# A graph network kernel: looking up each edge column on its own, with one wait each, in place of five at a time

## The chip, the cores and the metric

The kernel runs on one core of a Trainium2 chip. The metric is the device time of one execution in microseconds. Four compute engines work beside each other: TensorE (PE in the profile), VectorE (DVE), ScalarE (ACT) and GpSimd (POOL). SyncE (SP) issues loads and stores. Engines tell each other of finished work by semaphores, and a transfer (DMA) counts its semaphore up when it has landed.

## The reference, cut to what matters

Four graph layers run over 1250 nodes of 768 features and 20000 edges, each behind a layer norm and with a residual. The change lies in the second, a relational graph convolution with 34 edge types:

```
seg  = edge_type * n + dst
agg  = segment_sum(x[src], seg, 34 * n)          # 20000 edges
cnt  = segment_sum(ones, seg, 34 * n)
mean = agg / max(cnt, 1)                         # per relation and node
h1   = einsum('rni,rio->no', mean, W_rel) + x @ W_root + b_rgcn
xw   = h1 @ W_gcn
out  = segment_sum(xw[src] * norm, dst, n) + xw * dinv**2 + b_gcn
```

The other three layers (two graph convolutions in one, an attention layer, one graph convolution) stand before and behind it and are untouched.

## The kernel before, in words

The kernel does not form `agg`. For each relation it lists the source nodes that occur in it, gathers their feature rows in chunks of 128 rows, and multiplies each chunk by the relation's weights. The products ("messages", 128 rows of 768) are stored to a table in HBM, and every edge later picks its row from there with its weight 1/cnt. This gives a relation stage with 34 relations and some 136 chunks, and a message stage behind it, in which the products by `W_root` are added too.

In the relation stage each engine has its own program, written out by hand, and semaphores set the order:

- GpSimd keeps a ring of four row tiles (`x_ring`, `RING` = 4) full. For chunk c + 3 it loads the number of its slot list (`chunk_pos`), copies the list's 128 node numbers into a column of the tile `stage` (L670) and issues an indirect DMA that gathers the rows (L674, `R.got`). It may do so only when DVE has copied chunk c - 1 out of the same ring tile (`R.copied`, DVE's L1413). Then it waits for the rows of chunk c + 2 and tells DVE (`R.ready`).
- Beside that GpSimd looks up, for every column of 128 edges, two numbers per edge: where its message will stand (`slot_table`) and its weight (`inv_table`). Both are indirect DMAs of four bytes per edge (L685, `R.col_got`). Their keys stand in `keys` (in the tile `table`), are copied to `stage` (`take_keys`, L680) and the found numbers are copied back to the same columns (`keep`, L690). There are 157 columns. `PER` = 5 columns go with each round of four chunks, and what is left over in a short loop behind it (L727), one at a time. Nobody but the message stage reads the results.
- DVE copies a chunk's rows to `rows` (L1413), TensorE transposes them (L1503, 6 per chunk) and multiplies (L1512, 36 matmuls per chunk); ScalarE and DVE split each transposed tile into a high and a low part (L955, L1417), ScalarE writes the products out (`rel_out`), SyncE stores them. SyncE also loads each relation's weights (L543), two halves a relation, as soon as the landing tile is free; ScalarE and DVE split these too (L944, L1425).

At the end of the stage GpSimd waits for all gathers, all kept columns and DVE's last copy, and counts up `R.stored`. DVE's and SyncE's parts of the message stage wait for that. Then GpSimd gathers messages (L759, L763), four columns at a time.

## Time and profile before

| | |
|---|---|
| median of 3 runs | 2737.91 us (2733.82 to 2741.12) |
| the profiled execution | 2733.82 us, span 2732.2 us |
| TensorE busy, of the span | 2346.3 us, 86% |
| DVE busy | 1542.0 us, 56% |
| ScalarE busy | 1072.0 us, 39% |
| GpSimd busy | 947.3 us, 35% |
| relation stage, by the timeline | about 640 to 1597 us |
| message stage behind it | from about 1600 us |

A busy share over the whole span is a mean over stages with different limits. In the timeline a row gives the start in us from the span's start, the time of the instruction in us, the engine, the line of the kernel, the operation, and in brackets how long the engine had been idle before and what ended that. Waits on semaphores are no rows: they show as idle time before the next instruction. An indirect DMA's time on GpSimd is the issue, not the transfer.

### The profile page before, as it was taken

What the parts mean: (1) busy time and instruction counts of PE and PEld (TensorE: products, weight loads), DVE (VectorE), ACT (ScalarE), POOL (GpSimd) and SP (SyncE); (2) the same over time, 40 slices, a digit from 0 to 9 for tenths busy, and PEclk for the clock granted to TensorE, in tenths of its full rate; (3) what the DMA queues carried; (4) which work ended last, traced back from release to release, by engine and by line L of the source; (5) the groups of instructions that cost most, each with busy time, mean ns of one, the idle gap of its engine ahead of it and who ended that gap; (6) DMA issues with size and microseconds to landing.
All of it is one profiled execution on the core that took longest, in us unless ns stands there. A gap on an engine that the chain in (4) does not pass through costs nothing.

```text
span 2732.2 us, 49629 instructions
## 1 busy us (share of the span) xinstructions
PE 2346.3 (86%) x13014; PEld 2195.1 (80%) x13015; DVE 1542.0 (56%) x2626; ACT 1072.0 (39%) x1833; POOL 947.3 (35%) x1171
## 2 busy tenths in 40 slices
PE   3677757886999999999999977688788879978799
PEld 1355757886999999999999965567688879978799
DVE  6655585465444444444444456777546776677634
ACT  3212312323444443444444445555332355355421
POOL 4676100105555555454555547766200000000000
PEclk9999878998999999999999998988899989989999
DMA  6000101355655556565655557676502010011102
GB/s 221 1 0 0 53 0 66 120 205 172 217 186 197 197 194 206 182 211 186 217 184 205 194 184 224 206 214 201 168 12 87 29 41 0 12 58 52 52 12 103
DMA packets 117614, 346.41 MB, mean 127 GB/s; under 512 B 28615, under 2 KB 29595, under 8 KB 117509
## 3 DMA queue, kind: packets, MB, share of 16 engines
q1 hardware_dynamic: 73045, 205.21, 20.7%
q0 software_dynamic: 44528, 140.69, 16.9%
q8 instruction: 22, 0.36, 0.1%
q14 instruction: 19, 0.16, 0.0%
HBM read 258.18 MB, written 91.47 MB: 128 GB/s over the span
## 4 chain that ended last, share of the span: by engine, by line
PE 66%; DVE 12%; issue 7%; ACT 4%; DMA 3%; POOL 3%; DVEq 2%; POOLq 1%; ACTq 0%; SPq 0%
PE ps L1512 46%; PE ps L1569 10%; PE ps L1503 5%; PE ps L1639 4%; POOL land L763 3%; DMA land<-messages,stage 2%; DVE h_act L1099 1%; ACT land L847 1%; DVE xw L1469 1%; DVE agg_w L1121 1%; DVE w_a L1024 1%; ACT agg_w L817 1%; DVE land L1112 1%; DVE land L1157 1%; DVE land L1328 1%
## 5 line engine op out<-in xcount | busy, mean ns | idle before, releaser
L1512 PE MATMUL ps<-w_a,h_t 128*128 128x384 f32 x4968 | 913.3, 340 | 6.0 <-issue 3.5
L1512 PEld LDWEIGHTS ps<-w_a,h_t 128*128 128x128 f32 x4968 | 867.7, 190 | 13.6 <-issue 9.9
L1569 PE MATMUL ps<-xw,agg_w 128*128 128x384 f32 x2800 | 539.2, 355 | 119.3 <-DVE agg_w L1121 84.4
L1569 PEld LDWEIGHTS ps<-xw,agg_w 128*128 128x128 f32 x2800 | 524.4, 201 | 131.4 <-issue 114.7
L1512 PE MATMUL ps<-xw,h_t 128*128 128x384 f32 x2448 | 451.9, 341 | 0.0
L1417 DVE TENSOR_TENSOR h_t<-ps,h_t 128x256 fp32r<-128x256 f32 x408 | 172.9, 424 | 493.7 <-ACT h_t L955 488.6
L1512 PEld LDWEIGHTS ps<-xw,h_t 128*128 128x128 f32 x2448 | 429.1, 188 | 0.0
L955 ACT ACTIVATE h_t<-ps 128x256 fp32r<-128x256 f32 x408 | 156.8, 384 | 535.7 <-PE ps L1512 415.8
L1713 PE MATMUL ps<-xw,agg_w 128*128 x736 | 196.5, 408 | 79.1 <-DVE xw L1469 77.0
L763 POOL DMA_INDIRECT land<-messages,stage x184 | 219.2, 1191 | 83.8 <-issue 45.6
L674 POOL DMA_INDIRECT h_act<-h_table,stage x139 | 147.2, 1059 | 291.2 <-DVE land L1413 259.8
L1713 PEld LDWEIGHTS ps<-xw,agg_w 128*128 128x128 f32 x736 | 145.9, 223 | 126.5 <-issue 126.3
L991 ACT ACTIVATE xw<-land,table x184 | 171.3, 937 | 168.0 <-SPq L568 130.2
L1469 DVE SCALAR_TENSOR_TENSOR xw<-land,table,xw x184 | 187.0, 1016 | 75.4 <-ACT xw L991 68.8
L1503 PE MATMUL ps<-ident,land 128*128 128x128 f32 x1176 | 165.1, 278 | 55.8 <-DVE land L1037 32.9
L1503 PEld LDWEIGHTS ps<-ident,land 128*128 128x128 f32 x1176 | 142.5, 143 | 64.9 <-issue 42.4
L685 POOL DMA_INDIRECT stage<-slot_table,stage x171 | 167.2, 978 | 66.0 <-issue 63.7
L637 POOL DMA_INDIRECT marks<-ones,stage x157 | 163.4, 1041 | 75.6 <-POOL stage L628 38.0
L685 POOL DMA_INDIRECT stage<-inv_table,stage x171 | 164.9, 965 | 55.0 <-issue 54.7
L1030 DVE TENSOR_TENSOR h_t<-ps,h_t 128x256 fp32r<-128x256 f32 x183 | 74.1, 422 | 145.1 <-ACT h_t L783 144.2
L783 ACT ACTIVATE h_t<-ps 128x256 fp32r<-128x256 f32 x153 | 58.9, 385 | 245.6 <-PE ps L1512 171.2
L1639 PE MATMUL ps<-land 128*128 128x512 bf16 x552 | 115.6, 360 | 41.7 <-DVE land L1268 41.7
(225 smaller groups left out, 2140.2 us busy)
## 6 DMA issues: line engine op xcount, KB each, us to landing
land<-in_L_gnn_W_rel SPq DMA_DIRECT2D x68, 1152.0 KB, 7.4
messages<-land SPq DMA_DIRECT2D x136, 384.0 KB
land<-x_state SPq DMA_DIRECT2D x40, 384.0 KB, 3.1
messages<-land POOLq DMA_DIRECT2D x34, 384.0 KB, 2.6
land<-in_L_gnn_W SPq DMA_DIRECT2D x10, 1152.0 KB, 5.6
x_state<-land SPq DMA_DIRECT2D x30, 384.0 KB, 2.3
adj<-x_state SPq DMA_DIRECT2D x10, 384.0 KB, 3.2
h_act<-x_state SPq DMA_DIRECT2D x1, 3840.0 KB, 12.8
```

What stands on the lines that cost most here:

```text
L637: pool.indirect_dma_start(out=marks[k], out_offset=bass.IndirectOffsetOnAxis(stage[:, 4 * u + k:4 * u + k + 1], 0), in_=ones[:, 0:1], in_o ...
L685: pool.indirect_dma_start(out=found[:, a, m:m + 1], out_offset=None, in_=tab, in_offset=bass.IndirectOffsetOnAxis(key_at[:, a, m:m + 1], 0))\
L763: pool.indirect_dma_start(out=y_ring[:, b, :], out_offset=None, in_=messages, in_offset=bass.IndirectOffsetOnAxis(stage[:, b:b + 1], 0)).t ...
L955: act.activation(h_t[:, 0, 2 * g:2 * g + 2, :], turn_group(g).rearrange("p (k n) -> p k n", k=2), ACT.Copy)\
L991: act.activation(part(0, q, k), landed(q, k), ACT.Copy, scale=edge_weight[:, ds(j, 1)]).then_inc(Q.yhigh, 1)
L1417: dve.tensor_tensor(h_t[:, 1, 2 * g:2 * g + 2, :], turn_group(g).rearrange("p (k n) -> p k n", k=2), h_t[:, 0, 2 * g:2 * g + 2, :].bitcast ...
L1469: dve.scalar_tensor_tensor(part(1, q, k), landed(q, k), edge_weight[:, ds(j, 1)], part(0, q, k).bitcast(F32), ALU.mult, ALU.subtract).then ...
L1503: ins = pe.transpose(turn_out(k), tile[:, k * P:(k + 1) * P], ident[:])
L1512: ins = pe.matmul(acc(h), h_t[:, a, k, :], w[:, b, k, h * HF:(h + 1) * HF], start=(k == 0 and a == 0 and b == 0), stop=(stop and k == KB - ...
L1569: ins = pe.matmul(ps[:, 2 + 2 * u + h, 0:wide], agg_w[:, a, b, :], xw[:, c, b, h * HF:h * HF + wide], start=first, stop=last, skip_group_c ...
L1639: ins = pe.matmul(ps_flat[:, lo:hi], oh[:, k, 0:P], oh[:, k, P + lo:P + hi], start=False, stop=True, skip_group_check=True)
L1713: ins = pe.matmul(rel_acc(t)(h), agg_w[:, 0, k, :], part(b, q, k)[:, h * HF:(h + 1) * HF], start=False, stop=True, skip_group_check=True)
```

## The change

A look-up is now one column from end to end. It copies its two key columns to `stage`, waits for that copy, and issues its two indirect DMAs. Later in the same chunk it waits for their landing and copies the found numbers back. Two sets of four `stage` columns alternate (`m % 2`), each with a landing semaphore of its own (`col_got[0]`, `col_got[1]`). The first of a round's four chunks does two columns, the other three one each. The two helpers for the row gather are one: the slot copy stands behind the look-ups and behind the wait for DVE, directly ahead of the gather, with a wait for the copy between.

```diff
--- before.py
+++ after.py
@@ -95,7 +95,7 @@
         self.got = [sem(f"rel_got{k}") for k in range(RING)]
         self.ready = sem("rel_ready")
         self.col_addr = sem("rel_col_addr")
-        self.col_got = sem("rel_col_got")
+        self.col_got = [sem(f"rel_col_got{k}") for k in range(2)]
         self.col_kept = sem("rel_col_kept")
         self.copied = sem("rel_copied")
         self.whigh = sem("rel_whigh")
@@ -197,7 +197,7 @@
     CH = -(-CH // RING) * RING
     CW = CH + 2 * RING
     PER = RING + 1
-    COLS = PER * (CH // RING + 1)
+    COLS = PER * (CH // RING) + 2
     KEYS = NR * NP
     TAB = KEYS + P
     MEND = -(-(E + 2 * P) // P)
@@ -664,36 +664,35 @@
             pool.wait_ge(K.filled, 16 * unused)
             pool.sem_inc(turn_taken, 1)
 
-            def place(c, k):
+            def gather(c, k, copies):
 
                 at = pool.value_load(chunk_pos[0:1, ds(c, 1)], min_val=0, max_val=NT * NR - 1)
                 pool.tensor_copy(stage[:, k:k + 1], node_list[:, ds(at, 1)]).then_inc(R.addr, 1)
-
-            def gather(k):
-
+                pool.wait_ge(R.addr, copies)
+                pool.sem_inc(turn_taken, 1)
                 pool.indirect_dma_start(out=x_ring[:, k, :], out_offset=None, in_=h_table,
                                         in_offset=bass.IndirectOffsetOnAxis(stage[:, k:k + 1], 0)).then_inc(R.got[k], 16)
-            key_at = stage[:, RING:RING + 2 * PER].rearrange("p (a n) -> p a n", a=2)
-            found = stage[:, RING + 2 * PER:RING + 4 * PER].rearrange("p (a n) -> p a n", a=2)
-
-            def take_keys(j, n):
-                pool.tensor_copy(key_at[:, :, 0:n], keys[:, :, ds(j, n)]).then_inc(R.col_addr, 1)
-
-            def look_up(m):
-
+
+            def look_up(j, u):
+
+                at = RING + 4 * u
+                pool.tensor_copy(stage[:, at:at + 2], keys[:, :, ds(j, 1)].rearrange("p a n -> p (a n)")).then_inc(R.col_addr, 1)
+                pool.wait_ge(R.col_addr, j + 1)
+                pool.sem_inc(turn_taken, 1)
                 for a, tab in enumerate((slot_table, inv_table.bitcast(I32))):
-                    pool.indirect_dma_start(out=found[:, a, m:m + 1], out_offset=None, in_=tab,
-                                            in_offset=bass.IndirectOffsetOnAxis(key_at[:, a, m:m + 1], 0))\
-                        .then_inc(R.col_got, 16)
-
-            def keep(j, n):
-                pool.tensor_copy(keys[:, :, ds(j, n)], found[:, :, 0:n]).then_inc(R.col_kept, 1)
-
-            take_keys(0, PER)
+                    pool.indirect_dma_start(out=stage[:, at + 2 + a:at + 3 + a], out_offset=None, in_=tab,
+                                            in_offset=bass.IndirectOffsetOnAxis(stage[:, at + a:at + a + 1], 0))\
+                        .then_inc(R.col_got[u], 16)
+
+            def keep(j, u, done):
+
+                at = RING + 4 * u + 2
+                pool.wait_ge(R.col_got[u], done)
+                pool.sem_inc(turn_taken, 1)
+                pool.tensor_copy(keys[:, :, ds(j, 1)].rearrange("p a n -> p (a n)"), stage[:, at:at + 2]).then_inc(R.col_kept, 1)
+
             for c in range(RING - 1):
-                place(c, c)
-                pool.wait_ge(R.addr, c + 1)
-                gather(c)
+                gather(c, c, c + 1)
             for c in range(RING - 2):
                 pool.wait_ge(R.got[c], 16)
                 pool.sem_inc(R.ready, 1)
@@ -702,45 +701,30 @@
                 for k in range(RING):
                     c = RING * i + k
                     ahead, near = (k + RING - 1) % RING, (k + RING - 2) % RING
-                    place(c + (RING - 1), ahead)
-                    if k == 0:
-                        pool.wait_ge(R.col_addr, i + 1)
-                        pool.sem_inc(turn_taken, 1)
-                    for m in ((0, 1), (2, 3), (4,), ())[k]:
-                        look_up(m)
-
-                    pool.wait_ge(R.addr, c + RING)
-                    pool.sem_inc(turn_taken, 1)
+                    mine = (0, 1) if k == 0 else (k + 1,)
+                    for m in mine:
+                        look_up(PER * i + m, m % 2)
+
                     pool.wait_ge(R.copied, c)
                     pool.sem_inc(turn_taken, 1)
-                    gather(ahead)
+                    gather(c + (RING - 1), ahead, c + RING)
 
                     pool.wait_ge(R.got[near], 16 * i + (16 if k < 2 else 32))
                     pool.sem_inc(R.ready, 1)
-                    if k == RING - 1:
-                        pool.wait_ge(R.col_got, 32 * PER * i + 32 * PER)
-                        pool.sem_inc(turn_taken, 1)
-                        keep(PER * i, PER)
-                        take_keys(PER * i + PER, PER)
+                    for m in mine:
+                        keep(PER * i + m, m % 2, 32 * ((3, 2)[m % 2] * i + m // 2 + 1))
 
             more = pool.value_load(ctl_half[0:1, 2:3], min_val=1, max_val=ECP)
+            rest = PER * fours + more
             with pool.Fori(0, more) as v:
                 j = nc.s_assert_within(PER * fours + v, 0, COLS - 1, skip_runtime_bounds_check_because="the table has room for all")
-                pool.wait_ge(R.col_addr, fours + v + 1)
-                pool.sem_inc(turn_taken, 1)
-                take_keys(j, 1)
-                pool.wait_ge(R.col_addr, fours + v + 2)
-                pool.sem_inc(turn_taken, 1)
-                look_up(0)
-                pool.wait_ge(R.col_got, 32 * PER * fours + 32 * v + 32)
-                pool.sem_inc(turn_taken, 1)
-                keep(j, 1)
-            kept = fours + more
+                look_up(j, 0)
+                keep(j, 0, 96 * fours + 32 * v + 32)
 
             for sm, extra in ((R.got[0], 16), (R.got[1], 16), (R.got[2], 16), (R.got[3], 0)):
                 pool.wait_ge(sm, fours * 16 + extra)
                 pool.sem_inc(turn_taken, 1)
-            pool.wait_ge(R.col_kept, kept)
+            pool.wait_ge(R.col_kept, rest)
             pool.sem_inc(turn_taken, 1)
             chunks = pool.value_load(ctl_rel[0:1, NR:NR + 1], min_val=1, max_val=CH)
             pool.wait_ge(R.copied, chunks + 2)
@@ -757,7 +741,7 @@
                     pool.wait_ge(Q.ylow, i * LAND + (u + 1) * QUAD)
                     pool.sem_inc(turn_taken, 1)
                     pool.tensor_copy(stage[:, u * QUAD:(u + 1) * QUAD], edge_slot[:, ds(j, QUAD)]).then_inc(R.col_kept, 1)
-                    pool.wait_ge(R.col_kept, kept + i * 2 + (u + 1))
+                    pool.wait_ge(R.col_kept, rest + i * 2 + (u + 1))
                     pool.sem_inc(turn_taken, 1)
                     for b in range(u * QUAD, (u + 1) * QUAD):
                         pool.indirect_dma_start(out=y_ring[:, b, :], out_offset=None, in_=messages,
```

GpSimd's program, the first chunk of the loop (k = 0) before: the copy at L670 is of the gather's slots, L685 are the look-ups of two columns, L674 is the gather. The keys were copied before.

```order
L670 COPY stage<-land 128x1
L707 REGISTER_ALU
L685 DMA stage<-slot_table,stage 128x1 [waits rel_col_addr]
L685 DMA stage<-inv_table,stage 128x1
L685 DMA stage<-slot_table,stage 128x1
L685 DMA stage<-inv_table,stage 128x1
L712 REGISTER_ALU
L674 DMA h_act<-h_table,stage 128x768 [waits rel_addr,rel_copied]
```

Four look-up DMAs in a row stand between the slot copy and the gather, and nothing waits for their landing. After, the second chunk (k = 1), which does one column; L679 copies keys, L683 are the look-ups, L670 copies slots, L673 is the gather, L692 keeps what was found:

```order
L679 COPY stage<-table 128x2
L680 REGISTER_ALU
L683 DMA stage<-slot_table,stage 128x1 [waits rel_col_addr]
L683 DMA stage<-inv_table,stage 128x1
L708 REGISTER_ALU
L669 ISA [waits rel_copied]
...
L670 COPY stage<-land 128x1
L671 REGISTER_ALU
L673 DMA h_act<-h_table,stage 128x768 [waits rel_addr]
L690 ISA [waits rel_got3]
L692 COPY table<-stage 128x2 [waits rel_col_got0]
```

Both copies now stand directly ahead of a DMA that waits for them, and the chunk ends with a wait for its own column. Before, the last chunk of a round (k = 3) had no look-up, and the only wait for landings and the only key copy stood at its end:

```order
L712 REGISTER_ALU
L674 DMA h_act<-h_table,stage 128x768 [waits rel_addr,rel_copied]
L721 ISA [waits rel_got1]
L690 ISA [waits rel_col_got]
L690 COPY table<-stage 128x2x5
L680 ISA
L680 COPY stage<-table 128x10
```

These two copies of five columns are now ten copies of one column, spread over the four chunks.

## Rows read from the trace of the kernel before

**Rows 1.** The page's chain that ended last, share of the span by line.

```profile
PE ps L1512 46%; PE ps L1569 10%; PE ps L1503 5%; PE ps L1639 4%; POOL land L763 3%; DMA land<-messages,stage 2%; DVE h_act L1099 1%; ACT land L847 1%; DVE xw L1469 1%; DVE agg_w L1121 1%; DVE w_a L1024 1%; ACT agg_w L817 1%; DVE land L1112 1%; DVE land L1157 1%; DVE land L1328 1%
```

**Rows 2.** Busy time in stretches, us and (count) by engine; clock, DMA share, GB/s.

```profile
640.00:660.00 20.00, 18.12 (x93) 17.51 (x94) 10.38 (x18) 8.34 (x16) 14.10 (x18) 0.80 0.35 97
...
1000.00:1200.00 200.00, 199.89 (x1207) 198.46 (x1205) 88.30 (x157) 86.90 (x158) 108.17 (x144) 1.00 0.58 199
```

**Rows 3.** GpSimd's waits, 720 to 1500 us: who waited for whom, us, times, longest.

```profile
POOL h_act L674 <- DVE land L1413: 224.4, 52, 6.5
```

**Rows 4.** GpSimd's timeline over one round: start, us, line, operation, idle before it.

```profile
712.58 0.20 POOL L690 COPY table<-stage 128x10 int32 x1
...
718.84 0.96 POOL L674 DMA_INDIRECT h_act<-h_table,stage  x1 [0.30 <-issue]
719.80 0.20 POOL L670 COPY stage<-land 128x1 int32 x1
720.15 0.98 POOL L685 DMA_INDIRECT stage<-slot_table,stage  x1 [0.16 <-issue]
...
727.17 0.18 POOL L670 COPY stage<-land 128x1 int32 x1 [1.00 <-DMA h_act<-h_table,stage]
...
731.79 0.96 POOL L674 DMA_INDIRECT h_act<-h_table,stage  x1 [1.70 <-DVE land L1413]
...
738.93 1.36 POOL L674 DMA_INDIRECT h_act<-h_table,stage  x1 [5.99 <-DVE land L1413]
740.29 0.20 POOL L690 COPY table<-stage 128x10 int32 x1
```

**Rows 5.** GpSimd's groups: count, busy us, mean ns, idle time before and its releasers.

```profile
L763 POOL DMA_INDIRECT land<-messages,stage x184 | 219.2, 1191 | 83.8 <-issue 45.6 <-POOL stage L759 37.6 <-DVE xw L1469 0.6
...
L759 POOL COPY stage<-table 128x4 int32 x46 | 9.7, 210 | 42.0 <-DVE xw L1469 25.4 <-issue 16.5
```

**Rows 6.** GpSimd's timeline at the end of the stage's first round.

```profile
654.93 0.95 POOL L670 COPY stage<-land 128x1 int32 x1
...
659.43 0.20 POOL L690 COPY table<-stage 128x10 int32 x1 [1.62 <-DMA h_act<-h_table,stage]
659.89 0.20 POOL L680 COPY stage<-table 128x10 int32 x1 [0.26 <-issue]
661.02 0.58 POOL L670 COPY stage<-land 128x1 int32 x1 [0.94 <-issue]
```

**Rows 7.** GpSimd's timeline: the loop's first copy, then the stage's end.

```profile
637.83 0.39 POOL L670 COPY stage<-land 128x1 int32 x1 [5.45 <-issue]
...
1577.21 0.20 POOL L690 COPY table<-stage 128x10 int32 x1
...
1577.88 0.19 POOL L680 COPY stage<-table 128x2 int32 x1 [0.35 <-POOL stage L680]
1578.88 0.97 POOL L685 DMA_INDIRECT stage<-slot_table,stage  x1 [0.81 <-POOL stage L680]
1580.16 0.96 POOL L685 DMA_INDIRECT stage<-inv_table,stage  x1 [0.30 <-issue]
1583.49 0.19 POOL L690 COPY table<-stage 128x2 int32 x1 [2.38 <-DMA stage<-inv_table,stage]
1600.17 0.19 POOL L759 COPY stage<-table 128x4 int32 x1 [16.49 <-issue]
```

**Rows 8.** The weight load: SyncE's timeline, and stretches as in rows 2.

```profile
713.12 1.08 SPq L543 DMA_DIRECT2D land<-in_L_gnn_W_rel  x2
...
713.00:718.00 5.00, 5.00 (x32) 4.97 (x31) 1.41 (x3) 1.61 (x4) 3.38 (x5) 1.00 0.86 289
...
723.00:728.00 5.00, 5.00 (x33) 4.97 (x33) 1.65 (x4) 1.55 (x3) 2.90 (x5) 1.00 0.57 191
728.00:733.00 5.00, 5.00 (x32) 4.97 (x32) 1.61 (x5) 2.39 (x5) 2.93 (x4) 1.00 0.46 180
```

**Rows 9.** The row gathers of L674, 700 to 1500 us.

```profile
DMA to landing us min/median/max: 3.6/3.9/4.7
```


## The prediction

> **What bounds the kernel now.** I read the chain of waits first, by engine and line. Its largest share is TensorE at L1512, 46% of the span [rows 1]: the products of the dense layers and, above all, of the relation stage. The busy times by stretch come next. In the relation stage (about 640 to 1600 us) TensorE is busy 199.89 of 200 us at a full granted clock, while GpSimd is busy only 108.17 [rows 2]. So the stage is TensorE's, and GpSimd may lose time there as long as it has some to lose. How much that is, the next two views say. In the table of waits GpSimd stands before its row gathers for DVE's copy of an earlier chunk for 224.4 us in 780 us [rows 3]. The timeline of one round of four chunks shows it instruction by instruction [rows 4]. Here the gathers at 731.79 and 738.93 wait 1.70 and 5.99 us for DVE. The round runs from the copy that keeps the columns at 712.58 to the next one at 740.29: 27.7 us, that is 6.93 us a chunk, which is TensorE's pace. There are 34 such rounds: the first place copy of the loop stands at 637.83, the last keep at 1577.21 [rows 7], 939.4 us, or 27.63 a round. GpSimd's own work in a round is therefore 27.7 - 1.7 - 6.0 = 20.0 us, and its reserve 7.7 us.
>
> **What the change takes and adds on GpSimd.** Only this engine's program changes. The loads, the transfers, DVE, ScalarE, TensorE and SyncE do what they did, in the same order. The number of look-ups is the same, 10 indirect DMAs a round, and so is that of the gathers, 4. New is how often GpSimd stops between them.
>
> Today a round's look-ups run without a stop. One copy takes five columns' keys, the five look-ups follow in groups of 2, 2 and 1, and one wait at the end of the round covers all the landings. In the round shown that wait costs nothing: the keep at 740.29 stands directly behind the gather that started at 738.93 [rows 4]. The copy of a gather's slots stands ahead of the look-ups (719.80), so it is long done when its gather, behind the look-ups, needs it. In the changed kernel every look-up has its own copy, its own wait for that copy and, later in the same chunk, its own wait for the landing. The slot copy stands directly ahead of its gather, with a wait between.
>
> *Price of a copy followed by a wait and an indirect DMA.* The round of before hardly has this, but two other places do: the message gathers (46 copies, 37.6 us idle behind them: 0.82 each) [rows 5] and the last column's look-up (copy at 1577.88, DMA at 1578.88: 1.00 us from start to start) [rows 7]. With the copy's 0.19 us that is 1.01 from start to start. I take 1.00, the row whose instructions the new code repeats. The low end is the 0.35 us between the slot copy and the look-up behind it (719.80 to 720.15 in [rows 4]), where no wait stands between. The two DMAs of a look-up start 1.27 us apart, and one takes 0.96.
>
> - One look-up: 1.00 + 1.27 + 0.96 = 3.23 us. One gather: 1.00 + 0.96 = 1.96 us.
> - Five and four of them: 16.2 + 7.8 = 24.0 us a round, against 20.0 for everything today. If this were all, the reserve of 7.7 us would hide it and nothing would change.
>
> *Price of the wait for the landing.* The last column shows it alone: second DMA issued at 1580.16, keep copy at 1583.49, 3.33 us [rows 7]. In a chunk with one look-up the second DMA starts 2.27 us after the chunk's copy, so the keep copy comes at 2.27 + 3.33 = 5.60. The gather beside it is through at 3.23 + 1.96 = 5.19 and hides all but 0.4. From a keep to the next copy of keys it is 0.46 us (659.43 to 659.89 [rows 6]), so such a chunk takes 6.06 us. The chunk with two look-ups: its last DMA starts at 3.23 + 2.27 = 5.50, the keep comes at 8.83, and it takes 9.29 us. A round is 9.29 + 3 x 6.06 = 27.5 us, and with some 0.4 for the branch (the 1.13 us from 659.89 to 661.02 in [rows 6] holds it beside a load of a slot number; an estimate) 27.9. That is TensorE's 27.7 once more, with the whole reserve gone, and without traffic from anybody else.
>
> *Price of the traffic.* The 3.33 us are from the end of the stage, where no weights are being loaded. In every round a coming relation's weights go through the same 16 DMA engines: they are issued at 713.12, and the engines' busy share is 0.86 in the five us from there, against 0.46 from 728 on [rows 8]. No row gives the landing of a look-up there. A gather gives the nearest: the one at 718.84 has landed only shortly before the copy at 727.17, which waited for it. Less some 0.8 us for the load of the slot number, that is about 7.5 us, against a median of 3.9 from issue to landing over the gathers for which the trace gives it [rows 9]. So one wait a round grows by between 0 (when the look-up misses that stretch) and 3.6 us. Today all this is hidden, since nothing waits for a look-up before the round ends. I take 3.2, near the gather's 3.6, because every round has its load, and with one look-up in every chunk one of them must fall into it. For collisions of GpSimd's copies and gathers with DVE's (a copy of 0.95 us in place of 0.19 at 654.93 [rows 6], a gather of 1.36 us beside those of 0.96 in [rows 4]) I add 0.3 a round. The round then comes to 27.9 + 3.2 + 0.3 = 31.4 us.
>
> *Sum.* The GpSimd round is 31.4 - 27.6 = 3.8 us longer than TensorE's, times 34 rounds: +128 us. Off that goes what GpSimd has in hand at the stage's end. Today it is idle for 16.49 us before its first message copy at 1600.17 [rows 7]. Some 2.5 of these it needs anyway, for loads and waits behind the last one (an estimate), so 14 are its reserve. That reserve holds the head start of the ring too, since both ends are counted from the loop's first copy. The result is 128 - 14 = +114 us. The pieces at the start are small: the first key copy (0.20 us at 659.89 [rows 6]) is gone from ahead of the first slot copy, and two of the first three gathers start up to 0.8 later behind their copies. That is under 1 us either way, and I count none of it. The table of columns is six words narrower (its memset 564 words in place of 570): nothing. The tail beyond the loop does one column, as now, with one copy less.
>
> The profiled execution took 2733.8 us (span 2732.2), 4.1 below the median of the runs shown, 2737.9. With +114 the profiled time would be 2848, and the median 2852. **I predict 2852 us.** The ends of the likeliest case: with only half the traffic and no collisions a round is 29.5 (+50, 2788); with 3.33 grown to 3.7 in every chunk and all of the 3.6 it is about 33.4 (+182, 2920).
>
> **Rivals.**
>
> *The reserve suffices (about 10%).* The round stays under some 28.0 us, at which 34 x (28.0 - 27.6) uses up the 14 us. For it: without traffic my sum is 27.9, at the very edge, and if the stall behind a copy were 0.7 in place of 1.00 the nine of them would give 2.7 us back. Against it: the 46 stalls of this kind average 0.82 behind the copy, and the weight load comes in every round. Time: 2738, and this is the end on the other side: not slower. The Trainium skill speaks for it, in "DMA: Bandwidth & Descriptors", section "Anatomy of one DMA — SWDGE (gpsimd) path": a fixed cost of about 2.0 us and hardly anything for 512 bytes. By that figure (an estimate from the page) the keep would be ready at 2.27 + 2.0, ahead of the gather's end, the waits would cost nothing, and a round with the traffic would stay near 28. The row has 3.33 from issue to keep, and I go by the row.
>
> *The traffic counts twice (about 8%).* If a landing is late in two chunks a round, because the weights' two halves spread over two of GpSimd's longer chunks, the round is 34.5 and the sum 34 x 6.9 - 14 = +221: 2959. For it speaks that the DMA share is still 0.57 in the five us from 723 on [rows 8]. Against it, the chunks are 6 to 9 us long, so the next chunk's second DMA is mostly issued when the load is nearly over.
>
> *Faster (about 2%).* GpSimd's burst of four indirect DMAs no longer meets the weight load at full length, and the first gather starts a little earlier. TensorE has no idle time to give back in the stage, so this is worth 1 us at most.
>
> TensorE's clock is no case of its own. Behind its 22.9 us gap it was granted 0.80 of full speed over 640 to 660 [rows 2], and gaps of 3 to 4 us a round may cost it some. But it has that much in hand while GpSimd sets the pace: it only makes the first rival less likely.
>
> **Chances.** Slower as worked out 80%, the first rival 10%, traffic twice 8%, faster 2%. About 0.3%, some 8 us, is what a measurement can tell from no change. Slower by more: 0.88; within: 0.10; faster: 0.02. The range of 2775 to 2950 holds nearly all of the likeliest case (a round of 29.1 to 34.3 us) and about half of the heavy one; no change is left outside. The likeliest one's own range is 2788 to 2920.
>
> **What would show it.** In the profile after, GpSimd's wait for DVE's row copy (L1413) before the gathers should be nearly gone. TensorE should be idle in the stage for 10 to 12% of the time, in one or two gaps a round, and its granted clock there below 1.00. The loop of 34 rounds should take about 1068 us instead of 939. Idle time behind each key copy and each slot copy should be 0.8 us, and before the keep copies there should be waits for landings, under 1 us in most chunks and around 3 in one a round. I am wrong if GpSimd still waits for DVE for several us in each round; wrong in the stall if the DMAs behind the copies start in under 0.6 us; wrong in the traffic if the keeps wait equally long in all chunks.

## The result, and the profile after

The changed kernel takes 2827.99 us (2826.45 to 2830.72, 4 runs) against 2737.58 beside it: ratio 1.0332, 95% interval 1.0314 to 1.0350, or +90 us. Forecast were 2852 (+114), with a range of 2775 to 2950. Its profiled execution took 2819.55 us, 8 less than that median; its span is 2817.9, 85.7 longer than before's.

The chain that ended last, by engine and by line, is another one:

```profile
PE 30%; issue 19%; DMA 15%; POOL 13%; DVE 11%; POOLq 5%; ACT 4%; DVEq 2%; ACTq 0%; SPq 0%
PE ps L1496 14%; DMA stage<-inv_table,stage 12%; PE ps L1553 10%; POOL stage L683 5%; PE ps L1623 4%; POOL land L747 3%; POOLq L669 3%; POOL table L692 2%; DMA land<-messages,stage 2%; POOL stage L679 2%; PE ps L1487 1%; DVE h_act L1083 1%; POOL h_act L673 1%; ACT land L831 1%; DVE agg_w L1105 1%
```

TensorE's share fell from 66% to 30%, and L1512, now L1496, from 46% to 14% [rows 1]. In its place stand landings of look-ups (`stage<-inv_table`, 12%) and GpSimd's own lines L683, L679, L692 and L669. The time by stretch, columns as in [rows 2]:

```profile
800.00:900.00 100.00, 92.01 (x531) 90.14 (x531) 40.27 (x71) 37.57 (x68) 57.95 (x91) 0.97 0.53 182
1000.00:1200.00 200.00, 186.57 (x1110) 182.07 (x1111) 83.92 (x148) 82.31 (x147) 118.95 (x188) 1.00 0.52 177
1200.00:1400.00 200.00, 185.17 (x1100) 180.37 (x1099) 78.66 (x141) 77.94 (x141) 115.49 (x183) 1.00 0.55 185
```

TensorE, at 199.89 of 200 us before, now has 186.57 and 185.17: 7% idle. Its granted clock is 0.97 in one of the three stretches and 1.00 in the others (2.4 GHz is 1.00, 1.2 GHz is 0.50). What GpSimd waits for (720 to 1590 us), and TensorE under it:

```profile
POOL stage L683 <- POOL stage L679: 114.3, 143, 0.9
POOL table L692 <- DMA stage<-inv_table,stage: 97.4, 32, 4.1
POOL h_act L673 <- POOL stage L670: 92.6, 107, 1.0
...
PE ps L1487 <- DVE land L1397: 60.3, 53, 2.9
```

The wait for DVE's row copy of 224.4 us [rows 3] is gone from the list. TensorE's transposes (L1487) now wait 60.3 us for that row copy (L1397), which itself waits for GpSimd's signal that the rows are there. GpSimd in turn stands behind its own copies (114.3 us at 143 key copies, 92.6 at slot copies: 0.80 to 0.87 each) and behind landings: 97.4 us in 32 waits over about 28 rounds, 3.4 a round. That is one long wait a round and almost nothing in the other chunks, as one round shows (the first row is the round's second key copy):

```profile
1009.21 0.77 POOL L679 COPY stage<-table 128x2 int32 x1
...
1014.29 0.97 POOL L673 DMA_INDIRECT h_act<-h_table,stage  x1 [0.87 <-POOL stage L670]
1015.27 1.47 POOL L692 COPY table<-stage 128x2 int32 x2
1016.69 0.18 POOL L679 COPY stage<-table 128x2 int32 x1
1017.67 0.97 POOL L683 DMA_INDIRECT stage<-slot_table,stage  x1 [0.80 <-POOL stage L679]
1018.94 0.95 POOL L683 DMA_INDIRECT stage<-inv_table,stage  x1 [0.30 <-issue]
1019.90 0.19 POOL L670 COPY stage<-land 128x1 int32 x1
1020.95 0.97 POOL L673 DMA_INDIRECT h_act<-h_table,stage  x1 [0.86 <-POOL stage L670]
1025.42 0.19 POOL L692 COPY table<-stage 128x2 int32 x1 [3.49 <-DMA stage<-inv_table,stage]
1025.54 0.18 POOL L679 COPY stage<-table 128x2 int32 x1
...
1029.80 0.97 POOL L673 DMA_INDIRECT h_act<-h_table,stage  x1 [0.86 <-POOL stage L670]
1030.78 0.19 POOL L692 COPY table<-stage 128x2 int32 x1
1030.91 0.18 POOL L679 COPY stage<-table 128x2 int32 x1
```

Each key copy has its DMA 0.8 us behind it, each slot copy 0.86 (before, where no wait stood between a copy and a DMA, it was 0.16 [rows 4]). The keeps at 1015.27 and 1030.78 stand directly behind the gather; the one at 1025.42 waits 3.49 us. That column was looked up while the weights were loading. SyncE's issue and the stretches behind it, as in [rows 8]:

```profile
1016.81 1.08 SPq L543 DMA_DIRECT2D land<-in_L_gnn_W_rel  x2
...
1018.00:1023.00 5.00, 5.00 (x33) 4.97 (x32) 1.42 (x4) 1.97 (x4) 2.75 (x4) 1.00 0.87 312
1023.00:1028.00 5.00, 5.00 (x31) 5.00 (x30) 1.24 (x3) 1.20 (x3) 1.48 (x4) 1.00 0.82 294
1028.00:1033.00 5.00, 3.57 (x23) 3.26 (x22) 1.00 (x3) 0.77 (x2) 3.18 (x6) 1.00 0.44 134
```

The load starts at 1016.81, the DMA share is 0.87 and 0.82 to 1028, and the look-up's two DMAs (1017.67, 1018.94) fall into it. The keep copy comes 6.5 us behind the second one, against 3.33 in the quiet end of the stage [rows 7]. The last five microseconds also show where TensorE pays: 3.57 of 5.

The loop's first and last gather, and its end:

```profile
641.90 0.97 POOL L673 DMA_INDIRECT h_act<-h_table,stage  x1 [0.87 <-POOL stage L670]
...
1675.23 0.97 POOL L673 DMA_INDIRECT h_act<-h_table,stage  x1 [0.87 <-POOL stage L670]
1677.11 0.19 POOL L692 COPY table<-stage 128x2 int32 x1 [0.91 <-DMA stage<-inv_table,stage]
...
1680.40 0.95 POOL L683 DMA_INDIRECT stage<-inv_table,stage  x1 [0.30 <-issue]
1684.36 0.18 POOL L692 COPY table<-stage 128x2 int32 x1 [3.02 <-DMA stage<-inv_table,stage]
1687.64 0.59 POOL L743 COPY stage<-table 128x4 int32 x1 [3.10 <-issue]
1689.10 0.97 POOL L747 DMA_INDIRECT land<-messages,stage  x1 [0.87 <-POOL stage L743]
```

The same two gathers before:

```profile
643.74 0.95 POOL L674 DMA_INDIRECT h_act<-h_table,stage  x1 [0.30 <-issue]
...
1575.84 1.36 POOL L674 DMA_INDIRECT h_act<-h_table,stage  x1 [5.99 <-DVE land L1413]
```

From the first gather in the loop to the last are 1033.3 us for 135 chunks, 30.62 for four; before it is 932.1 us, 27.62. The keep that ends the loop stands at 1677.11 (before: 1577.21 [rows 7]), the first message gather at 1689.10, 87.9 later than before's (1601.22); the rest of the program gives 2 us back.

### The profile page after: what moved, and what is told of

The parts are those of the page before. It is cut to its first block, busy times and chain, and to the rows that moved or that the text cites. A ratio compares the mean times of both kernels' runs of the same rounds, so it can differ in the third digit from the quotient of the medians.

```text
span 2817.9 us, 50548 instructions
## 1 busy us (share of the span) xinstructions
PE 2367.2 (84%) x12981; PEld 2203.0 (78%) x13015; DVE 1543.5 (55%) x2626; ACT 1074.6 (38%) x1833; POOL 1046.5 (37%) x1442
## 4 chain that ended last, share of the span: by engine, by line
PE 30%; issue 19%; DMA 15%; POOL 13%; DVE 11%; POOLq 5%; ACT 4%; DVEq 2%; ACTq 0%; SPq 0%
PE ps L1496 14%; DMA stage<-inv_table,stage 12%; PE ps L1553 10%; POOL stage L683 5%; PE ps L1623 4%; POOL land L747 3%; POOLq L669 3%; POOL table L692 2%; DMA land<-messages,stage 2%; POOL stage L679 2%; PE ps L1487 1%; DVE h_act L1083 1%; POOL h_act L673 1%; ACT land L831 1%; DVE agg_w L1105 1%
## 5 line engine op out<-in xcount | busy, mean ns | idle before, releaser
L1496 PE MATMUL ps<-w_a,h_t 128*128 128x384 f32 x4968 | 913.1, 340 | 5.3 <-issue 3.1
L1496 PEld LDWEIGHTS ps<-w_a,h_t 128*128 128x128 f32 x4968 | 868.0, 190 | 12.0 <-issue 8.2
L1553 PE MATMUL ps<-xw,agg_w 128*128 128x384 f32 x2800 | 539.4, 355 | 119.0 <-DVE agg_w L1105 84.3
L1496 PE MATMUL ps<-xw,h_t 128*128 128x384 f32 x2448 | 457.2, 344 | 0.0
L1496 PEld LDWEIGHTS ps<-xw,h_t 128*128 128x128 f32 x2448 | 434.6, 190 | 0.0
L1487 PE MATMUL ps<-ident,land 128*128 128x128 f32 x1176 | 169.9, 282 | 123.7 <-DVE land L1397 67.6
L1697 PE MATMUL ps<-xw,agg_w 128*128 x736 | 203.0, 419 | 75.2 <-DVE xw L1453 73.4
L1487 PEld LDWEIGHTS ps<-ident,land 128*128 128x128 f32 x1176 | 140.0, 144 | 148.9 <-issue 128.0
L683 POOL DMA_INDIRECT stage<-slot_table,stage x171 | 171.1, 1000 | 136.7 <-POOL stage L679 136.7
L683 POOL DMA_INDIRECT stage<-inv_table,stage x171 | 174.1, 1018 | 59.0 <-issue 59.0
L673 POOL DMA_INDIRECT h_act<-h_table,stage x139 | 135.8, 977 | 120.4 <-POOL stage L670 114.3
L1623 PE MATMUL ps<-land 128*128 128x512 bf16 (+1 forms) x519 | 111.0, 352 | 43.7 <-DVE land L1252 41.8
```

Source lines behind the costliest of these rows:

```text
L673: pool.indirect_dma_start(out=x_ring[:, k, :], out_offset=None, in_=h_table, in_offset=bass.IndirectOffsetOnAxis(stage[:, k:k + 1], 0)).th ...
L683: pool.indirect_dma_start(out=stage[:, at + 2 + a:at + 3 + a], out_offset=None, in_=tab, in_offset=bass.IndirectOffsetOnAxis(stage[:, at + ...
L1487: ins = pe.transpose(turn_out(k), tile[:, k * P:(k + 1) * P], ident[:])
L1496: ins = pe.matmul(acc(h), h_t[:, a, k, :], w[:, b, k, h * HF:(h + 1) * HF], start=(k == 0 and a == 0 and b == 0), stop=(stop and k == KB - ...
L1553: ins = pe.matmul(ps[:, 2 + 2 * u + h, 0:wide], agg_w[:, a, b, :], xw[:, c, b, h * HF:h * HF + wide], start=first, stop=last, skip_group_c ...
L1623: ins = pe.matmul(ps_flat[:, lo:hi], oh[:, k, 0:P], oh[:, k, P + lo:P + hi], start=False, stop=True, skip_group_check=True)
```

## The experiments

"Round" is four chunks of the loop, from the first and the last of its gathers in the run's trace, as just shown; the ratio is to the kernel before on the same chip, with its 95% interval, and the last column is what the ratio makes of some 2737 us. A trace is of one execution, up to 9 us from its kernel's median.

| run | round, us | ratio (interval) | in us |
|---|---|---|---|
| before | 27.62 | 1 | 0 |
| the change | 30.62 | 1.0332 (1.0314 to 1.0350) | +90 |
| slots early | 32.38 | 1.0539 (1.0516 to 1.0563) | +148 |
| keys once a round | 28.17 | 1.0015 (0.9996 to 1.0034) | +4 |
| keeps late | 28.51 | 1.0074 (1.0047 to 1.0102) | +20 |
| a third of the weights | 28.16 | 0.9999 (0.9984 to 1.0014) | 0 |
| before + landing waits | 30.20 | 1.0256 (1.0237 to 1.0274) | +70 |
| before + slots late | 27.65 | 1.0003 (0.9991 to 1.0016) | +1 |
| slots a chunk ahead | 29.94 | 1.0230 (1.0193 to 1.0268) | +63 |
| before + eight look-ups | 33.29 | 1.0641 (1.0623 to 1.0659) | +175 |
| before + landing waits, a third | 27.69 | 0.9997 (0.9983 to 1.0010) | -1 |
| keeps late, slots early | 28.68 | 1.0109 (1.0090 to 1.0127) | +30 |
| the same, a third | 27.64 | 0.9992 (0.9973 to 1.0011) | -2 |
| before, a third | 27.67 | 0.9985 (0.9970 to 0.9999) | -4 |

The prediction's last step, 34 x (round - 27.6) - 14, gives for the seven rounds from 28.5 on +17, +23, +66, +74, +89, +149 and +179; measured are +20, +30, +63, +70, +90, +148 and +175. So the conversion from a round to the time holds over the whole scale. What was left to settle is what makes a round.

### Slots early

```diff
-                    gather(c + (RING - 1), ahead, c + RING)    # with the slot copy in it
+                    place(c + (RING - 1), ahead)               # ahead of the look-ups
+                    ...
+                    gather(ahead, c + RING)
```

> The changed kernel with the slot copy of the row gather put back ahead of the look-ups (the wait for it stays ahead of the gather). The four stalls behind the slot copies, 0.87 us each and 3.4 us a round, go. Theory A (a chunk of GpSimd is as long as the longer of two strands: its issue work, and the way from the look-up's second DMA to its landing): the landing takes the place of the stall, since a keep now waits for 3.0 us behind the second DMA in every chunk; the round stays 30 to 31 us and the time 2815 to 2845 us, with some 0.8 us of idle time before the keeps of all chunks. Theory B (stalls add up and each is given back in full): 30.7 - 3.4 = 27.3 us a round, under TensorE's 27.65, so 2738 us.

Measured: 2885.5 us, slower than the change by 57. Theory B falls, and A's number (2845 at most) is missed on the far side. One chunk of its timeline:

```profile
726.13 0.19 POOL L670 COPY stage<-land 128x1 int32 x1 [0.57 <-issue]
...
728.51 0.96 POOL L686 DMA_INDIRECT stage<-inv_table,stage  x1 [0.31 <-issue]
729.78 0.96 POOL L676 DMA_INDIRECT h_act<-h_table,stage  x1 [0.30 <-issue]
731.51 0.18 POOL L695 COPY table<-stage 128x2 int32 x1 [0.77 <-DMA stage<-inv_table,stage]
732.28 0.19 POOL L670 COPY stage<-land 128x1 int32 x1 [0.59 <-issue]
```

The four stalls are gone: the gather at 729.78 follows the second look-up DMA with 0.30 between. But the chunk still ends with the keep at 731.51, 3.00 us behind the start of that DMA, as A says. What A left out is behind the keep: the slot number of the next chunk can be loaded only when GpSimd's sequencer has come past the wait for the landing, and the slot copy then starts 0.59 us later. The change had this load hidden behind its look-ups. From slot copy to slot copy the chunk is 6.15 us; the change has 5.37 from 1025.54 to 1030.91.

### Keys once a round

```diff
-                pool.tensor_copy(stage[:, at:at + 2], keys[:, :, ds(j, 1)]...)    # per look-up
-                pool.wait_ge(R.col_addr, j + 1)
+                    if k == RING - 1:
+                        take_keys(PER * i + PER, PER)                             # five columns
```

> The changed kernel with the keys of five columns copied once a round, as before the change; landings are still waited for in each chunk and the slot copy is still late. The five stalls behind the key copies (4.0 us a round) go, and with them the look-up's DMAs start 1 us earlier in the chunk, so both strands get shorter. Theory A: chunks of 4.5 us, one of 7, and 3.4 for the weight load: about 25 us a round, under TensorE's 27.65, so 2738 us (2733 to 2745), and GpSimd waits for DVE again by 2 to 3 us a round. Theory B: 30.7 - 4.0 = 26.7, also 2738 us. If landings were the whole cost, it would stay at 2828.

Measured: 2740.9, no change that can be told. The time is as forecast, the round is not: 28.17, not 25, and no wait for DVE came back. The time stays all the same: 0.55 us a round come to some 19 us, and about 14 of them are in hand at the stage's end. Four of the five key stalls went, but the long landing wait grew from 3.4 us a round to 3.7 (4.28 in this one):

```profile
1050.22 1.08 POOL L673 DMA_INDIRECT h_act<-h_table,stage  x1 [0.85 <-POOL stage L670]
1055.58 0.19 POOL L693 COPY table<-stage 128x2 int32 x1 [4.28 <-DMA stage<-inv_table,stage]
```

and GpSimd's instructions are no shorter for it. By its parts (ten look-up and four gather DMAs at 0.96, 13.4; gaps between them 2.0 and 0.9; slot stalls 3.4, the key stall 0.8, landing waits 3.7; copies some 1.9) 26.1 are accounted for. The remaining 2 are instructions that took longer than their shortest: DMAs up to 1.7 in place of 0.96, slot copies and keeps up to 1.0 and 0.9 in place of 0.19.

### Keeps late

```diff
-                    for m in mine:
-                        keep(PER * i + m, m % 2, ...)
+                    if k == RING - 1:
+                        for m in range(PER):
+                            keep(PER * i + m, m, 32 * (3, 2)[m % 2] * (i + 1))
```

> The changed kernel with all five columns kept at the end of the round (five sets of stage columns): each look-up still has its own key copy and its stall, the slot copy is still late, only the waits for landings in each chunk go. Theory A: 30.7 - 3.4 = 27.3 us a round, just at TensorE's 27.65: 2738 to 2748 us. If the stalls behind the copies alone made the loss: 2828, unchanged.

Measured: 2760.5 us, above the 2748 of theory A: a fifth of the change's loss stays. GpSimd's waits over 720 to 1480 us, some 27 rounds:

```profile
POOL stage L679 <- DMA h_act<-h_table,stage: 27.6, 20, 2.1
POOL table L692 <- DMA stage<-inv_table,stage: 11.8, 16, 1.5
```

Of the landing waits of 3.4 us a round 0.4 are left, but the round falls by 2.1 only. In their place GpSimd waits 1.0 us a round for the rows of the gather before.

### A third of the weights

```diff
-                    sp.dma_start(w_raw[:, 3 * h:3 * h + 3, :],
-                                 w[:, 3 * h * P:3 * (h + 1) * P, :]...
+                    sp.dma_start(w_raw[:, 3 * h:3 * h + 1, :],
+                                 w[:, 3 * h * P:(3 * h + 1) * P, :]...
```

> The changed kernel with one of each three row blocks of the relations' weights loaded (the rest of the landing tile keeps old values, so the products are not the reference's): the weight load is a third. Theory A (the one long landing wait a round comes from the weight load on the same DMA engines): the wait of 3.4 us falls to about 1, the round to about 28.3, the time to 2740 to 2765 us. Rival (the long wait is the look-up queued behind GpSimd's own gathers): nothing changes, 2828 us.

Measured: 2736.9 us. The waits for landings (720 to 1480 us) and one stretch:

```profile
POOL table L692 <- DMA stage<-inv_table,stage: 6.6, 12, 1.2
...
1000.00:1200.00 200.00, 200.00 (x1208) 198.76 (x1207) 89.61 (x158) 86.78 (x157) 131.97 (x200) 1.00 0.43 139
```

6.6 us of waiting against 84.3 of the change in the same stretch, and TensorE at 200.00 of 200. The code that costs 90 us costs nothing once two thirds of the weight load are taken away. So the loss needs both: the waits, and the traffic they wait under. The round is 28.16 all the same, half a microsecond above TensorE's; over 34 rounds that is some 18 us, about what GpSimd has in hand at the stage's end.

### Before, with landing waits alone, and with late slots alone

```diff
                     pool.sem_inc(R.ready, 1)
+                    if k < 2:
+                        pool.wait_ge(R.col_got, 32 * PER * i + 64 * (k + 1))
```

> The kernel before with one thing of the change alone: the first two chunks of a round, which issue four look-up DMAs each, now wait for their landings in the same chunk. GpSimd's round of own work grows from 20.0 by the long wait under the weight load (3.4), about 1 us in each of the two chunks without it, and 0.6 for each slot number loaded behind such a wait: about 26 us, still under TensorE's 27.65. Theory A (what the change costs is what lies beyond the reserve of 7.7 us a round): no change, 2732 to 2745 us, and the waits for DVE's copy shrink by some 6 us a round. Rival (the landing waits cost by themselves, since they delay the signal that rows are ready): 34 x 3.4 = +116 us, 2854.

```diff
-                    place(c + (RING - 1), ahead)      # ahead of the look-ups
...
+                    place(c + (RING - 1), ahead)      # behind the wait for R.copied
+                    pool.wait_ge(R.addr, c + RING)
                     gather(ahead)
```

> The kernel before with the other part alone: the slot copy behind the wait for DVE, directly ahead of its gather, with the wait between. Four stalls of 0.87 us behind the copies: GpSimd's work goes from 20.0 to about 24 us a round. Theory A: no change, 2732 to 2745 us; waits for DVE shrink by about 4 us a round. Rival (each stall lies on the path from DVE's copy to the next gather and so to TensorE): 136 x 1.0 = +136 us.

The late slots alone cost nothing (2741.8 beside 2743.2), as theory A has it; its rival falls. The landing waits alone cost 70 us, and neither theory had that. Their round:

```profile
1046.03 0.95 POOL L685 DMA_INDIRECT stage<-inv_table,stage  x1 [0.31 <-issue]
1047.28 0.95 POOL L674 DMA_INDIRECT h_act<-h_table,stage  x1 [0.30 <-issue]
1053.06 0.18 POOL L670 COPY stage<-land 128x1 int32 x1 [4.82 <-issue]
...
1058.36 0.98 POOL L674 DMA_INDIRECT h_act<-h_table,stage  x1 [0.93 <-POOL stage L670]
1061.25 0.20 POOL L690 COPY table<-stage 128x10 int32 x1 [1.92 <-DMA h_act<-h_table,stage]
```

Here two waits are at work. The slot copy at 1053.06 stands 7.0 us behind the round's eighth look-up DMA (1046.03), a landing under the weight load with the load of a slot number behind it. And the keep at 1061.25 waits 1.92 us for the rows of the gather before. The second is not new work: it was there before, under the 5.99 us for DVE [rows 4], as the next run bears out.

### Before, with eight look-ups more

```diff
+                    for s in ((24, 25), (26, 27), (28, 29, 30, 31), ())[k]:
+                        pool.indirect_dma_start(out=stage[:, s:s + 1], ..., in_=slot_table, ...)
```

> The kernel before with eight more look-ups a round into unused columns (2, 2, 4 and 0 by chunk) and one wait for them at the round's end: a measured dose of GpSimd work, no new stall in the chunks. 20.0 + 8 x 1.26 = 30.1 us a round. Theory A (cost = 34 x (round - 27.6) - 14): +71, 2808 us (2795 to 2830). If GpSimd's time in the stage did not matter until some other limit: 2738. If the reserve were not there: 34 x 10.1 = +343.

Measured: 2916.4 us, +175, with a round of 33.29. Eight of these DMAs are 10.1 us, so the work without them is 23.2, not 20.0 (8 x 1.26 = 10.1; 33.29 - 10.1 = 23.2). The end of one round shows the difference:

```profile
1035.83 0.20 POOL L671 COPY stage<-land 128x1 int32 x1
1036.98 0.98 POOL L675 DMA_INDIRECT h_act<-h_table,stage  x1 [0.94 <-POOL stage L671]
1039.08 0.44 POOL L691 COPY table<-stage 128x10 int32 x1 [1.12 <-DMA h_act<-h_table,stage]
...
1040.80 0.19 POOL L671 COPY stage<-land 128x1 int32 x1 [1.14 <-issue]
```

Between the slot copy and the gather of the last chunk are 0.94 us, the rows of the gather before keep the round's end waiting for 1.12, and the next slot copy comes 1.14 behind the key copy. These 3.2 us are the difference. In the trace before the first two lay under the wait for DVE, and the third does not show (740.29 to 740.56). Taking that wait off the round as idle time had counted them as reserve. The first round before, in which GpSimd never waited for DVE, runs from 637.83 [rows 7] to 661.02 [rows 6]: 23.2 us. The reserve is 4.4 us, not 7.7.

### Slots a chunk ahead

```diff
+                    gather(ahead, c + RING)
+                    place(c + RING, k)      # of the next chunk's gather, ahead of the landing wait
```

> The changed kernel with the slot copy moved a chunk ahead: directly behind a gather the slots of the next one are loaded and copied, ahead of the wait for the landings. Against the run with the slots ahead of the look-ups (32.4 us a round, 2885 us) it has the same copies and waits, but the load of the slot number (0.57 to 0.91 us idle before the slot copy there, 3.1 a round) is done while the landing is awaited. Theory A: chunks of 5.6 us and one of 8.8, 3.4 for the weight load, 0.4 for the branch: 29.3 us a round, 34 x (29.3 - 27.6) - 14 = +44, 2780 us (2765 to 2800). Theory B' (the earlier gather is what hurt there, since look-ups then queue behind it): about 2885 again.

Measured: 2802.4 us, +63, just above the upper end of 2800; the round is 29.94 where 29.3 was expected. Against the slots ahead of the look-ups the one difference is where the slot number is loaded, and it is worth 2.4 us a round. B' falls: the gather is as early as there. Against the change itself this run lacks only the four stalls behind the slot copies, and they are worth 27 us.

### Landing waits with a third of the weights; late keeps with early slots

> The kernel before with the landing waits in the first two chunks, as in the run that had them alone (30.2 us a round, ratio 1.026), and with one of each three row blocks of the relations' weights loaded (so the products are not the reference's). Theory A, mended by that run (own work of before is 23.2 us a round, as in its first round, where nothing waited for DVE; the landing waits add about 7, of which some 3.5 come from the weight load): about 26.7 us a round, under TensorE's 27.65, so 2733 to 2745 us, with some us of waits for DVE back. Rival (the landing waits cost through the late signal that rows are ready, whatever the traffic): still 2800 or more.

Measured: 2736.8, ratio 0.9997. The 70 us of the landing waits are gone with the traffic.

> The changed kernel with the keeps at the end of the round and the slot copy ahead of the look-ups, so that of the three things only the stalls behind the five key copies stay (4.0 us a round). The run with the late keeps alone was at 28.5 us a round and 1.007 of before. Theory A: 28.5 - 3.4 = about 25.1 us of own work a round, under 27.65: no change against before, 2733 to 2745 us; with the landing waits gone, moving the slot copy forward now helps, where with them in place it cost 57 us. Rival (the early slot copy is bad by itself): 2780 us or more.

Measured: 2766.1, +30, and a round of 28.68 where 25.1 was expected. Both theory and rival are wrong in part: the early slot copy no longer costs 57 us, but it gains nothing either (+30 beside the +20 of late keeps alone, with intervals that overlap). The wait that took the place of the stalls, over 720 to 1480 us, and one instance of it:

```profile
POOL stage L670 <- DMA h_act<-h_table,stage: 67.1, 23, 4.0
...
1006.97 0.18 POOL L670 COPY stage<-land 128x1 int32 x1 [2.44 <-DMA h_act<-h_table,stage]
```

With no look-up to wait for inside a chunk, GpSimd gets to its wait for the rows of the gather before (`R.got`) sooner, and under the weight load these are late too.

> The changed kernel with late keeps and the slot copy ahead of the look-ups (28.7 us a round, ratio 1.011, where GpSimd waited 2.4 us a round for the rows of the gather before), now with one of each three row blocks of the relations' weights loaded (the products are not the reference's). Theory A, mended once more (under the weight load GpSimd sits out a late landing somewhere; with the look-ups' waits gone it is the gather's rows): that wait goes, the round is at TensorE's 27.65, 2733 to 2745 us. Rival (the gather waits because GpSimd issues its gathers too close together, whatever the other traffic): unchanged, 2760 us or more.

> A control: the kernel before with one of each three row blocks of the relations' weights loaded (the products are not the reference's). All theories: TensorE sets the pace with its work unchanged, so 2733 to 2742 us, no change; GpSimd's wait for DVE's copy grows by 1 or 2 us a round. If it came out below 2730, the equal times of the other runs with a third of the weights would owe something to TensorE's side.

Measured: 2736.4 us (ratio 0.9992) for late keeps with early slots, and 2736.3 (0.9985) for the control. With a third of the weights this wait goes as well, and the round is back at TensorE's pace. The control moves by 4 us, by its interval 8 at most, so the equal times above owe little to TensorE. GpSimd's wait for DVE in it, 224.4 us before over the same stretch [rows 3]:

```profile
POOL h_act L674 <- DVE land L1413: 241.8, 53, 6.1
```

That is 0.6 us a round more; 1 or 2 were expected.

## Why the prediction was right, and where its steps were off

- **Who sets the pace.** As forecast, GpSimd took over from TensorE: the wait for DVE is gone and landings and stalls stand in the chain.
- **The stall behind a copy.** 1.00 from copy to DMA was forecast; measured are 0.98 (1016.69 to 1017.67) and 1.05 (1019.90 to 1020.95). The nine of a round are all there.
- **The landing wait in an ordinary chunk: mis-sized.** It was put at 0.41 in each of four chunks, from a keep copy 3.33 us behind the second DMA. It is about 0: with early slots the keep comes 3.00 behind it, the gather hides that, and the keys' copy follows the keep at 0.12 (1025.42 to 1025.54) where 0.46 was taken. These are some 1.6 + 1.4 us a round too much. The 0.4 for the branch were too much as well: from a round's last keep to the next round's first key copy (1005.86 to 1005.99 in the same trace) it is 0.13, as between chunks.
- **The traffic.** 3.2 was taken for one wait a round; 97.4 us over 28.4 rounds are 3.4, and they come once a round. The rival with two late landings did not come true.
- **Collisions: mis-sized the other way.** 0.3 a round was taken. The look-up DMAs average 0.99 and 1.01 us, the key copies 0.29 in place of 0.19 and the keeps 0.41: about 2 us a round in all. DVE's rows of the round shown above, which stand beside its long GpSimd instructions:

```profile
1008.98 1.83 DVE L1409 TENSOR_TENSOR xw<-land,xw 128x768 fp32r<-128x768 f32 x2
...
1014.88 1.82 DVE L1409 TENSOR_TENSOR xw<-land,xw 128x768 fp32r<-128x768 f32 x2
```

The key copy at 1009.21 (0.77) and the two keeps at 1015.27 (1.47) stand beside them. Over 720 to 1480 us of this trace 80 of GpSimd's 694 instructions took over 1.3 times their line's shortest. Beside 78 of them DVE ran L1409, its part of the weights' split, and beside the other two its row copy (L1397); of the 215 instructions with nothing of DVE beside them none was long. So the trace puts the collisions beside DVE, as the prediction had it, and their size was off.
- **Luck in the total.** The errors have both signs: about 3.4 us a round too much for landings, gaps and branch, and about 1.9 too little for traffic and collisions. With them the sum would be 29.9, and 30.6 was measured; the other 0.7 is not accounted for. That the forecast missed by 24 us only (2852 against 2828) is in part because they cancel. The sum without any traffic, 27.9, lies near the 28.16 of the run with a third of the weights by the same luck.
- **The reserve: wrong, without effect on the sum.** 7.7 us were read from the waits for DVE; 4.4 is right, by the run with eight look-ups more and by the first round. The sum did not use it, as it built the new round from its parts. But the prediction also says that if the stalls were all, nothing would change. The four slot stalls alone are hidden (+1 us); all nine, with the keeps at the end of the round, cost 20 us. And two experiments were forecast from the 20.0 us and missed by 70 and 104.
- **The stage's end.** Some 2.5 of the 16.49 us idle there were put down as needed anyway. 3.10 are left in the changed kernel (ahead of 1687.64), so 13.4 were in hand where 14 was taken.
- **TensorE.** 10 to 12% of idle time was forecast, 7% came. The shorter round explains only part of that: 27.6 of 30.62 busy would be 10% idle. TensorE was busy for some 28.5 us a round instead of 27.6; no run here settles why. Its clock was forecast below 1.00 and is 0.99 over 640 to 1600 us, 1.00 in two of the three stretches shown.
- **The rival with the Trainium skill's figure** ("DMA: Bandwidth & Descriptors", section "Anatomy of one DMA — SWDGE (gpsimd) path", some 2.0 us for a small transfer): counted from the DMA's start, as the rival counts it, the trace differs, with 3.00 us to the keep copy without weight load and 6.5 under it. Counted from the end of GpSimd's own 0.96 us for the DMA, the quiet case is 2.04 us and agrees.

What cost the 90 us is shown to be GpSimd's round, which passed TensorE's pace by two things on top of work that had 4.4 us in hand: stalls behind copies, and waits on landings that are late under the weight load. With a third of the load it is 0 us. Which of its parts costs how much has no single answer, since they do not add: take four of the five key stalls away and 86 of the 90 are gone, take the landing waits away and 70 are, take the slot stalls away and 27 are. Take the slot stalls away by a copy ahead of the look-ups, so that its load stands behind the landing wait, and it is 57 more. The key stalls alone, put into the kernel before, were not run. That DVE's instructions lengthen GpSimd's is read from which of them overlap; no run took them away.

## What to carry to other kernels

An engine's waiting time for the engine it serves is not all reserve: whatever else it would have waited for in that time comes back when the wait goes. Read its work from a round in which it did not wait, or build the round from its parts. And a transfer whose result nobody needs soon should be waited for late and once: here one wait at the end of four chunks cost nothing beside a bulk load, while with a wait in every chunk one of them met that load in every round.

## What the runs showed of the hardware

- The copy that waits for a small indirect DMA comes 3.0 us behind the DMA's start with no weight load beside it (3.33 and once 3.96 at the stage's end), and 6.5 us behind it while 2.3 MB of weights go through the same engines (DMA share 0.82 to 0.87).
- An indirect DMA that waits for a copy starts 0.80 to 0.87 us after the copy's end; behind another indirect DMA it starts after 0.30.
- GpSimd's loads of a slot number cost nothing ahead of a landing wait and 0.6 us behind one (0.57 and 0.59 in the rows shown): 2.4 us a round between two orders of the same instructions.
- Copies of 0.19 us and indirect DMAs of 0.96 us on GpSimd took up to 0.94 and 1.75 us; over 720 to 1480 us of the changed kernel's trace only ever beside an instruction of DVE.
- TensorE with 7% of idle time in gaps kept its full granted clock in most of the stage (1.00, 2.4 GHz, over 1000 to 1400 us). In the stretch at 0.97 it fell to 0.50 twice, for 3.4 us each, both times behind a gap of 2.0 us; behind another of 2.1 us it did not.
